# A vision transformer block on eight cores: who makes the high halves of four pieces of split weights

**Trace summary.** The page is one execution under the profiler, slowest core; times in us unless marked ns, Lnnn a source line. Parts: engine busy times, 40 slices in busy tenths (PEclk is TensorE's granted clock), DMA queues, the critical chain, the costliest instruction groups (busy, mean ns, idle before and its releaser), DMA issues.

```text
span 570.3 us, 8721 instructions; the slowest of 8 cores (562.5 to 570.3 us)
## 1 busy us (share of the span) xinstructions
PE 481.5 (84%) x2952; PEld 401.3 (70%) x2952; DVE 348.0 (61%) x557; ACT 287.7 (50%) x415; POOL 275.6 (48%) x267
## 2 busy tenths in 40 slices
PE   4469753836558999997969999999999999999994
PEld 2236532625256888895747888987788799999993
DVE  3053385465659795566899776558886764682301
ACT  0032307794024857862256768444499764422241
POOL 3003089997413244888126435243445445447562
PEclk9779955766557999997889999999999999999998
DMA  7747957789933545499445557993577556798851
GB/s 152 227 159 147 110 193 240 258 233 264 306 120 114 166 135 183 88 183 278 141 107 152 150 169 183 176 283 116 151 198 253 178 176 193 218 259 257 252 166 31
DMA packets 64907, 105.00 MB, mean 184 GB/s; under 512 B 22240, under 2 KB 24928, under 8 KB 64864
## 3 DMA queue, kind: packets, MB, share of 16 engines
q1 hardware_dynamic: 56624, 77.99, 51.5%
q0 software_dynamic: 6656, 25.17, 13.5%
q10 hardware_dynamic: 1584, 1.29, 2.0%
HBM read 76.00 MB, written 18.48 MB: 166 GB/s over the span
## 4 chain that ended last, share of the span: by engine, by line
PE 72%; DVE 10%; issue 7%; ACT 5%; DMA 4%; SPq 1%; POOL 1%; POOLq 0%; DVEq 0%; ACTq 0%
PE ps L954 20%; PE ps L955 17%; PE ps L956 17%; PE ps L1026 5%; PE ps L979 5%; PE ps L1060 4%; DMA x<-in_xT 3%; DVE lows L784 3%; ACT probs L623 2%; PE ps L993 1%; PE ps L988 1%; ACT probs L631 1%; DVE sq L739 1%; PE ps L972 1%; DMA q_st<-lt_l 1%
## 5 line engine op out<-in xcount | busy, mean ns | idle before, releaser
L526 POOL TENSOR_TENSOR hid_l<-hid,hid_h 128x396 fp32r<-128x396 f32 x128 | 142.3, 1115 | 199.3 <-DVE hid_h L876 155.7
L667 ACT ACTIVATE hid<-ps,b1s 128x396 f32<-128x396 f32 x128 | 75.8, 592 | 135.9 <-PE ps L956 135.7
L954 PE MATMUL ps<-xn_h,wf 128*128 128x396 f32 x256 | 95.8, 374 | 6.7 <-issue 6.7
L954 PE MATMUL ps<-hid_h,wf 128*128 128x396 f32 x256 | 94.0, 367 | 0.0
L955 PE MATMUL ps<-xn_l,wf 128*128 128x396 f32 x256 | 89.8, 351 | 0.0
L956 PE MATMUL ps<-xn_h,wf 128*128 128x396 f32 x256 | 89.6, 350 | 0.0
L955 PE MATMUL ps<-hid_l,wf 128*128 128x396 f32 x256 | 88.4, 345 | 0.0
L956 PE MATMUL ps<-hid_h,wf 128*128 128x396 f32 x256 | 88.3, 345 | 0.0
L796 DVE SCALAR_TENSOR_TENSOR probs<-probs,ps 99x792 f32<-99x792 f32 x64 | 61.2, 975 | 27.7 <-ACT probs L623 27.4
L876 DVE CAST hid_h<-hid 128x396 fp32r<-128x396 f32 x96 | 39.8, 418 | 47.6 <-ACT hid L667 47.3
L784 DVE TENSOR_REDUCE lows<-ps 99x4 f32<-99x788 f32 x64 | 59.5, 968 | 9.9 <-PE ps L1026 9.8
(11 more groups left out here) (103 smaller groups left out, 714.6 us busy)
## 6 DMA issues: line engine op xcount, KB each, us to landing
wf<-w_halves SPq DMA_DIRECT2D x232, 256.0 KB, 3.7
w_halves<-wf POOLq DMA_DIRECT2D x16, 1024.0 KB, 6.5
stage<-in_w POOLq DMA_DIRECT2D x16, 512.0 KB, 8.3
q_st<-qc_h SPq DMA_DIRECT2D x16, 198.0 KB, 8.5
x_odd<-in_xT SPq DMA_DIRECT2D x2, 1188.0 KB, 10.5
k_st<-ka_h SPq DMA_DIRECT2D x12, 198.0 KB, 8.6
out_rows<-rows SPq DMA_DIRECT2D x32, 52.0 KB, 2.3
q_st<-qc_l SPq DMA_DIRECT2D x8, 198.0 KB, 11.5
```

The source lines that it names most:

```text
L526: nc.gpsimd.tensor_tensor(hid_l[:, c % H_RING], hid[:, c % H_RING], hid_h[:, c % H_RING].bitcast(F32), ALU.subtract).then_inc(hidl_ready, 1)
L667: nc.scalar.activation(hid[:, c % H_RING], ps[:, U0 + c % 2, 0:N], ACT.Relu, bias=b1s[:, expert_of(c), c % FB:c % FB + 1]).then_inc(hid_re ...
L954: mm(place, wh, mh, start=start, stop=False)
```

**Old kernel.**

| | us |
|---|---|
| median of three runs | 575.87 |
| lowest, highest | 574.03, 578.54 |
| the profiled execution's own time | 572.11 |
| its span, slowest core (6) | 570.3 |
| spans of the eight cores | 562.5 to 570.3 |
| PE, DVE, ACT, POOL busy on core 6 | 481.5, 348.0, 287.7, 275.6 |

**Task.**

```python
def reference(x, cls_tok, ...):
    h = _L0_tok_ref(x, L0_tok_W, L0_tok_b)                    # patches @ W.T + b + pos
    h = concatenate([cls_tok, h], axis=1)
    h = h + _L0_attn_ref(_layernorm(h), w_qkv, w_out, b_out)  # 16 heads of 16, stablemax3
    h = h + _L0_ffn_ref(_layernorm(h), W1, b1, W2, b2, Wu, bu)
...
def _L0_ffn_ref(x, W1, b1, W2, b2, Wu, bu):
    u = sigmoid(x @ Wu + bu)
    k = clip(ceil(u * 4), 1, 4)
    h = relu(einsum('bsd,edf->bsef', x, W1) + b1)             # D 256, F 1024, E 4
    y = einsum('bsef,efd->bsed', h, W2) + b2
    for i in range(1, 5):
        y_i = y of expert (s + i - 1) % 4
        out = out + where(k >= i, u / i, 0)[..., None] * y_i
```

**Patch.** The high half of each late cut is made by ScalarE (`late_high`, a copy to fp32r) with the waits that GpSimd had: the raw weights in the stage, the store of the piece that held the slots before, and the products that used them. GpSimd waits for a new semaphore, `whigh_by_scalar`, and makes the low half (`cut_rest`). The places are the same; the early pieces are as they were.

```diff
+        whigh_by_scalar = sem("whigh_by_scalar")
...
+        LATE_CUTS = CUTS[2 * len(EARLY_PIECES):]
...
+            def cut_rest(piece, second):
+
+                pool.wait_ge(whigh_by_scalar, LATE_CUTS.index((piece, second)) + 1)
+                nc.gpsimd.tensor_tensor(half_in_ring(piece, 2 * second + 1), raw_of_piece(piece, second),
+                                        half_in_ring(piece, 2 * second).bitcast(F32), ALU.subtract).then_inc(wlow_ready, 1)
+
             def cut(piece, second):
...
-                if piece in LATE_PIECES:
-                    pool.wait_ge((up_done, down_done)[second], 2 * piece + 2 - W_RING)
...
             for g in places:
-                for piece, second in CUTS[2 * len(EARLY_PIECES):]:
+                for piece, second in LATE_CUTS:
                     if g == late_place(piece, second):
-                        cut(piece, second)
+                        cut_rest(piece, second)
                         if second:
                             store_piece(piece)
...
+            def late_high(piece, second):
+                turn = GROUP_ORDER.index(piece // 2)
+                act.wait_ge(stage_in[turn % 2], 32 * (turn // 2 + 1))
+                act.wait_ge(*stored(same_slots(piece)[same_slots(piece).index(piece) - 1]))
+                act.wait_ge((up_done, down_done)[second], 2 * piece + 2 - W_RING)
+                nc.scalar.activation(half_in_ring(piece, 2 * second), raw_of_piece(piece, second), ACT.Copy).then_inc(whigh_by_scalar, 1)
+
             for g in places:
+                for piece, second in LATE_CUTS:
+                    if g == late_place(piece, second):
+                        late_high(piece, second)
                 for c in units(g - 1):
                     relu(c)
```

**Forecast.** TensorE was taken to set the pace where the change acts, with VectorE's row sum on the path at the end of the stretch. The change's sum was +0.4 us; the forecast was 576.0 us, range 569.5 to 580.5.

**After the run.** The kernel now needs 0.61% more time.

Over 20 runs of each the kernel took 577.68 us with the change and 575.24 us before (medians). The ratio is 1.0061, with a 95% interval of 1.0039 to 1.0083: slower by 0.6%, clear of noise. The forecast was 576.0 us, from a sum of +0.4 us for the change; the size of the loss was not foreseen.

What follows compares the result with a forecast made beforehand.

Steps and rivals of the forecast that it cites:

- sum of +0.4 us: Row sum before the mean: it ends at about 266.5 us, not 266.13, so the whole change costs +0.4 us.
- The step that failed: Piece 15 side 0: GpSimd can start its low half only at about 256.1 us, not 254.85, 1.25 later.
- The step that held: Before the mean: GpSimd reaches its addition at about 260.8 us, runs on gapless; row sum ends at about 266.5.
- The way to slower: Output projection: VectorE's subtraction lands in GpSimd's run, TensorE stalls 2 us, some 3 more later; 583 us; over 1% slower 0.12.

**Why the prediction was right in its range and wrong in its size.**

**What made the kernel slower.** The change did not move only work, it moved a wait. The copy for piece 15 side 0 needs its ring slots free, so it waits for the store of piece 12. GpSimd had that wait and lost 0.9 us by it, with nothing urgent behind. ScalarE has the attention's last high half right behind. It stood still for 3.44 us on the slowest core, and TensorE, which needs that half for the output projection, for 3.53 us, and 2.1 to 3.4 us on the others. With that one copy put behind the high half, and everything else of the change kept, the ratio to the kernel before went from 1.0061 to 0.9941 (0.9908 to 0.9974), and TensorE's wait was gone on all eight cores. That is the main cause, shown by an edit of order alone. The edit won more than the loss, because it also shifted GpSimd's work so that TensorE's older wait at the mean of the second layer norm went (3.67 us before on the slowest core, 0.03 at most here). The loss alone is seen with the first three high halves back on GpSimd: the wait at the projection is gone on all cores, the one at the mean stays (3.69 to 3.73 us), and the ratio is 1.0002.

**The step that failed: "the sixth copy stands in ScalarE's order behind the value copies, which end at 255.5, so GpSimd can start that low half only at about 256.1".** The prediction priced the place in ScalarE's order and left out the copy's own wait. In the trace of before, GpSimd's start on that piece, at 253.50, had 0.91 us of idle time in front of it that no instruction explained. It was the store of piece 12, which landed at 253.4, only 2.1 us ahead of the moment when ScalarE would come to the copy (255.5), and the prediction did not ask whether it would stay there. It did not. ScalarE made the second copy later than GpSimd had made that half, so the store was issued 1.9 us later, counted from the first transfer of the k stack (SyncE's gathering of the keys, at 236.24 us before and 240.77 after), and it took 14.4 us to land, not 10.8. That is 5.5 us in all, and less the 2.1 of slack it is the 3.4 that ScalarE stood still. With the first three high halves back on GpSimd the store went out early again, the sixth copy waited for nothing, and the kernel took 574.58 us against 573.75 (ratio 1.0002, interval 0.9972 to 1.0032). Why the store takes longer is not shown. That transfers of q are issued ahead of it fits all six kernels on all eight cores (9.4 to 11.1 us to landing in the three kernels that issue it ahead of the q transfers, 12.8 to 14.5 in the three that issue it behind the first two of them), but no run changed that order alone.

**The step that held: the row sum.** The prediction said that GpSimd would come to its addition at nearly the same time, run on without a gap, and hold the row sum until the end of the last low half, for +0.4 us in all. In the kernel with the first three high halves back on GpSimd, where the store is early, this is what happened: the row sum took 4.96 to 5.00 us on all cores, where it was 4.93 on the slowest one before, and the way from the k stack to the mean took 30.37 us, not 29.83 (medians of the cores). So the sum was a fair one for a kernel without the new wait. In the changed kernel itself the row sum came later, since TensorE was late, and took 3.55 us on the slowest core; TensorE's wait for it fell from 3.67 to 2.30 us there, but on two of the eight cores it stayed at 3.69.

**The hit on the range.** The result lies in the range because the range is 11 us wide (569.5 to 580.5), and not because of the sum, which lacked the term that made the loss. The forecast of 576.0 is also not quite the sum: 575.87, the median of before at that time, and 0.4 make 576.3.

**The sum as it was.** On the slowest core TensorE lost 3.53 us at the projection and got 1.37 back at the mean. The projection after the stop ran at the lower of TensorE's clock levels, 1.2 GHz (granted clock 0.51): its first ten products start 0.33 us apart where they were 0.18 apart, 1.5 us in all. The stretch from 265.8 to 269.0 us, core 6 (its length; busy us of PE, PEld, DVE, ACT and POOL; granted clock; the DMA engines' share and GB/s):

```profile
265.80:269.00 3.20, 3.18 (x10) 3.19 (x11) 0.00 (x0) 1.01 (x3) 2.88 (x4) 0.51 0.46 103
```

That makes +3.7; the measured way from stack to mean on this core grew from 30.04 to 33.89 us, +3.85. Behind the mean the cores got 0.9 us back in the median (304.03 to 303.11). So the profiles of the eight cores say 2.35 us (+3.25 less 0.9), the medians of the 20 runs 2.4, and the ratio 3.5 (0.0061 of 575). The term "+0.4" was too small by 2 to 3 us: the wait of 3.5 was missing.

**The way to slower was half seen.** The prediction's strongest way to slower had ScalarE's copies delay the attention halves and named the right instruction, VectorE's small subtraction ahead of the projection. But the stall of TensorE was to come from GpSimd's run holding that subtraction. That part is real and small. In the kernel with three copies back it took 1.30 us, not 0.35, and no core waited at the projection. The large part, in the changed kernel, was the 4.17 us that the subtraction waited for its input, which stood behind the waiting copy.

**It was not ScalarE's load.** In the 23 us of the earlier late pieces ScalarE was busy for 20.65 us, 2.4 more than before, and TensorE lost nothing there. With all eight copies left on ScalarE and one of them moved back by one instruction, the kernel was faster than before.

**Where the larger price lies.** In the kernel before, VectorE's row sum, both operands in SBUF, was held for 4.4 us by five GpSimd instructions in a row. With GpSimd made to wait until the row sum was done, the sum took 0.57 us on all cores, and the kernel took 568.44 us against 573.75 (ratio 0.991, interval 0.9881 to 0.994). The Trainium skill says in "SBUF — State Buffer", section "Who interferes with whom", that a VectorE instruction with two SBUF inputs contends with a GpSimd instruction that reads SBUF. In the section "SBUF: two separate sides" it says that the one that starts first has the shared ports for its whole instruction while the other is blocked. The trace agrees that a GpSimd instruction holds the sum back: it ended 0.43 us after the fifth of them, and alone it takes 0.57. But by one instruction it would have been held for 1.05 us at most, and it was held through five; the measurement decides.

**What to carry to other kernels.**

When work moves from one engine to another, its waits move with it: list each wait of the moved instruction, when it was last met before, and what stands behind it in the new engine's order. Here an idle time of 0.9 us marked "issue" in front of the old instruction was such a wait, and its 2 us of slack went because the same change delayed the transfer that meets it. If the wait cannot be avoided, the moved instruction goes behind the urgent one, not in front of it.

**What the runs showed of the hardware.**

A GpSimd run without a pause can hold a VectorE sum of two SBUF operands far beyond one instruction: 4.93 us on the slowest core of the kernel before (3.22 to 4.98 over the cores), 0.57 with the run held back. The sum waited through four boundaries between GpSimd instructions (261.71, 262.72, 263.69 and 264.67 us) and ended at 266.13, behind the pause of 0.08 us at 265.70 in which GpSimd waited for its own high half. Not every boundary is closed: in the kernel with the sixth copy behind the high half the row sum, started 0.54 us into one GpSimd instruction, was done in 0.93 us on core 4, with the next one stretched from 1.30 to 1.62 us. What opens one boundary and not another stays open. Moving GpSimd's run only moves the victim: with just the first three copies on ScalarE the row sum took 0.57 to 1.39 us and the sum of squares, later, 3.62.
